# Attention with FP4 weight preparation: a short VectorE scaling step in another form, and one 128x512 subtraction moved from VectorE to GpSimd

## What was changed

The scale step (multiply by 1/6, then max with 1e-12) becomes a scalar_tensor_tensor, whose second operand is a constant tile of one column, read as a broadcast. The subtraction for the low half of a weight unit is done by GpSimd, right behind the division of the next unit, and no longer by VectorE behind p_low. VectorE waits once, at its start, for the constant.

```diff
+        w_floor = sb("w_floor", [P, 1])
...
+            nc.gpsimd.memset(w_floor[:], 1e-12).then_inc(eps_set, 1)
...
+            def weight_low(u):
+                pool.wait_ge(wT_hi, u + 1)
+                nc.gpsimd.tensor_tensor(w_l, w_q[:], w_h, ALU.subtract).then_inc(wT_lo, 1)
...
-            pool.wait_ge(eps_set, 6)
+            pool.wait_ge(eps_set, 7)
...
                 weight_divide(t + 1, 1 - a)
+                weight_low(t)
                 if past(t, 3):
                     residual(t - 3)
...
             def weight_scale(u):
                 dve.wait_ge(w_amax_done, u + 1)
                 wait_past(dve, w_out_done, u)
-                nc.vector.tensor_scalar(w_scale[:], w_amax[:], 1 / 6, 1e-12, ALU.mult, ALU.max).then_inc(w_scale_done, 1)
+                nc.vector.scalar_tensor_tensor(out=w_scale[:], in0=w_amax[:], scalar=1 / 6, in1=w_floor[:].broadcast_to([P, WBLK]),
+                                               op0=ALU.mult, op1=ALU.max).then_inc(w_scale_done, 1)
...
-            def weight_low(u):
-                dve.wait_ge(wT_hi, u + 1)
-                nc.vector.tensor_tensor(w_l, w_q[:], w_h, ALU.subtract).then_inc(wT_lo, 1)
...
+            dve.wait_ge(eps_set, 7)
             masks()
...
                 p_low(t, 0)
-                weight_low(t)
                 weight_amax(t + 2, a, j + 1)
```

More of the change, by code:

```diff
@@ L881, in first_step @@
                 weight_inverse(2, 0)
-                weight_low(0)
                 values_low(1)
```

## What the kernel has to compute

```python
def fp4_quant_dequant(x):
    xb = x.reshape(shape[:-1] + (shape[-1] // BLOCK, BLOCK))
    scale = jnp.max(jnp.abs(xb), axis=-1, keepdims=True) / 6.0
    scale = jnp.maximum(scale, jnp.float32(1e-12))
    xn = xb / scale
    idx = jnp.searchsorted(_MID, jnp.abs(xn))
    q = _GRID[idx] * jnp.sign(xn) * scale
    return q.reshape(shape)

x = x + jnp.tanh(g_xattn[0]) * _L0_xattn_ref(_layernorm(x, axis=-1), ctx_1024, mask, Wq, Wk, Wv, Wo)
# FFN: fp4_linear quantises both of its operands
x = x + jnp.tanh(g_ffn[0]) * _L0_ffn_ref(_layernorm(x, axis=-1), w_gate, w_up, w_down)
```

## Where the time went without the edit

| | |
|---|---|
| median of three runs | 1078.3 us (1078.04 to 1078.62) |
| the profiled execution | 1077.89 us, span 1076.1 us |
| busy over the span | PE 94%, PEld 50%, DVE 85%, ACT 50%, POOL 43% |
| 0 to 120 us, attention's start (of 120 us) | PE 88.8, DVE 100.3, ACT 82.9, POOL 76.0 us |
| 400 to 1076 us, FFN (of 676 us) | PE 666.6, DVE 555.5, ACT 233.5, POOL 181.8 us |

### Profiler output for the unedited kernel

The page is one execution under the profiler, slowest core; times in us unless marked ns, Lnnn a source line. Parts: engine busy times, 40 slices in busy tenths (PEclk is TensorE's granted clock), DMA queues, the critical chain, the costliest instruction groups (busy, mean ns, idle before and its releaser), DMA issues.

```text
span 1076.1 us, 19421 instructions
## 1 busy us (share of the span) xinstructions
PE 1008.0 (94%) x6372; PEld 535.9 (50%) x6372; DVE 909.7 (85%) x1544; ACT 533.2 (50%) x947; POOL 465.2 (43%) x659
## 2 busy tenths in 40 slices
PE   3878999999999797999999999999999999999998
PEld 3655555555555443444444444444444444444444
DVE  6889999999999768878888888888788878887867
ACT  4768888888888443333433343334333433343221
POOL 3668888878888433222222232233223222322120
PEclk9889999999999998999999999999999999999999
DMA  7766777777774211322232223222322232223213
GB/s 237 127 119 152 170 157 161 156 150 168 152 167 101 46 20 37 70 59 58 46 73 56 56 46 73 65 47 46 73 66 46 47 72 66 46 54 66 66 37 84
DMA packets 278867, 95.22 MB, mean 88 GB/s; under 512 B 262555, under 2 KB 265243, under 8 KB 278837
## 3 DMA queue, kind: packets, MB, share of 16 engines
q1 hardware_dynamic: 277925, 94.59, 41.1%
q10 hardware_dynamic: 912, 0.25, 0.1%
HBM read 21.71 MB, written 8.39 MB: 28 GB/s over the span
## 4 chain that ended last, share of the span: by engine, by line
PE 61%; DVE 1%; ACT 1%; POOL 1%; issue 0%; DMA 0%; SPq 0%; ACTq 0%; DVEq 0%; POOLq 0%
PE down_ps L1684 21%; PE up_ps L1661 20%; PE gate_ps L1661 20%; PE late_ps L1701 1%; DMA hTl<-h_l 0%; DVE h_neg L1500 0%; ACT squares L1346 0%; ACT z L1352 0%; DVE z_x L1456 0%; DVE h_x L1494 0%; POOL f_rstd L1293 0%; SPq L1247 0%; ACT h_h L1381 0%; ACT row L1342 0%; DVE z_amax L1442 0%
## 5 line engine op out<-in xcount | busy, mean ns | idle before, releaser
L1306 POOL TENSOR_TENSOR h_q<-h_neg,h_nscale 128x768 f32<-128x768 f32 (+1 forms) x62 | 99.8, 1610 | 323.4 <-DVE h_neg L1500 323.4
L1661 PE MATMUL gate_ps<-Fh,zTh 128*128 128x512 f16 (+1 forms) x384 | 139.4, 363 | 3.4 <-ACT silu L1369 2.3
L1369 ACT ACTIVATE silu<-gate_ps 128x512 f32<-128x512 f32 (+1 forms) x96 | 53.5, 557 | 178.5 <-PE gate_ps L1661 178.4
L1661 PE MATMUL up_ps<-Fh,zTh 128*128 128x512 f16 (+1 forms) x384 | 139.4, 363 | 2.1 <-DVE h L1477 2.1
L1661 PE MATMUL up_ps<-Fh,zTl 128*128 128x512 f16 (+1 forms) x384 | 139.4, 363 | 0.0
L1661 PE MATMUL gate_ps<-Fl,zTh 128*128 128x512 f16 (+1 forms) x384 | 139.4, 363 | 0.0
L1661 PE MATMUL gate_ps<-Fh,zTl 128*128 128x512 f16 (+1 forms) x384 | 139.4, 363 | 0.0
L1661 PE MATMUL up_ps<-Fl,zTh 128*128 128x512 f16 (+1 forms) x384 | 139.4, 363 | 0.0
L1477 DVE SCALAR_TENSOR_TENSOR h<-up_ps,silu 128x512 f32<-128x512 f32 (+1 forms) x96 | 62.1, 647 | 87.7 <-PE up_ps L1661 86.7
L1684 PE MATMUL down_ps<-Fh,hTh 128*128 128x512 f16 x341 | 130.0, 381 | 4.1 <-DMA hTl<-h_l 4.1
L1684 PE MATMUL down_ps<-Fl,hTh 128*128 128x512 f16 x341 | 130.0, 381 | 0.0
(11 more groups left out here) (222 smaller groups left out, 2484.6 us busy)
## 6 DMA issues: line engine op xcount, KB each, us to landing
w_raw<-in_units SPq DMA_DIRECT2D x33, 256.0 KB, 2.7
X<-in_x SPq DMA_DIRECT2D x32, 256.0 KB, 3.1
out_x<-X SPq DMA_DIRECT2D x32, 256.0 KB, 2.3
X<-in_Wk SPq DMA_DIRECT2D x2, 512.0 KB, 8.0
X<-in_Wq SPq DMA_DIRECT2D x2, 512.0 KB, 9.6
X<-in_Wv SPq DMA_DIRECT2D x1, 1024.0 KB, 10.6
X<-in_Wo SPq DMA_DIRECT2D x1, 1024.0 KB, 11.1
queries<-q_row SPq DMA_TRANSPOSE x64, 3.3
```

Of the source, the lines that this page charges most:

```text
L1306: nc.gpsimd.tensor_tensor(blocks(h_q[:, halves[i]]), blocks(h_neg[:, halves[i]]), block_scalars(h_nscale[:, half_blocks[i]], half_blocks[i ...
L1369: nc.scalar.activation(silu[:, i, 0:width(c)], gate_ps[i][:, 0:width(c)], ACT.Silu, scale=1 / (X_SCALE * W_SCALE)).then_inc(S["silu"], 1)
L1661: last = nc.tensor.matmul(dst[:, 0:width(c)].rearrange("p (u n) -> p u n", n=P), x[:, a, at], w[:, units + first:units + first + count, k, :],
```

## On the chip

Change in run time: +0.42%.

The changed kernel takes 1082.7 us (median of six runs, 1080.9 to 1083.4), the kernel before 1078.6 us (six runs, 1078.0 to 1079.9). The ratio is 1.0042, with a 95% interval of 1.0028 to 1.0057: the change costs 4 to 5 us (4.1 us between the medians, 4.5 us by the ratio). In the profiled executions (1083.4 and 1077.9 us) the spans differ by 5.5 us. The first matmul of the FFN stage starts at 380.20 us, against 374.80 us before, so 5.4 of the 5.5 us arise ahead of the FFN.

The account below looks back on a forecast made before the run. The prediction took the attention stage's pace to pass from VectorE to GpSimd: 3 to 5 us more over 30 steps, less 1 to 3 us given back at the start and last step, gives 2 us more, 1080.3 us, range 1071 to 1087.

Parts of the forecast that it names:

- VectorE sets the pace before: Attention stage, kernel before: VectorE is busy 220.8 of 230 us, with 9.55 us of work in each 9.94 us step.
- GpSimd's step of 8.84 us without waits, 0.64 us of it handovers between its own instructions: Attention step before: GpSimd is busy 8.2 us; 0.64 us of its idle 1.74 us is handovers, which stay.
- 1.06 to 1.27 us for the subtraction: Low half of a weight unit on GpSimd: costs between a 128x512 operation with a broadcast operand and one with two full.
- The way to the other side: GpSimd's subtraction takes about 0.8 us with float16 operands, steps 9.65 us, kernel about 1069 us; faster by over 0.2%: chance 0.3.
- A GpSimd step of 9.9 to 10.1 us, with 0.05 us of waits on top: Attention step after: GpSimd with the added subtraction takes over the pace, 0.1 to 0.2 us over the 9.94 us before.
- The scale step's new form takes 0.35 us at most, because the old one is slow: VectorE's 32-column scale step: falls from 0.68 us to at most 0.35 us, the time of a reciprocal of the same size.
- 3 to 5 us more in the middle, 1 to 3 us given back at the start and the end: Attention stage: 30 steps lose 3 to 5 us; VectorE's relief returns 1 to 3 us at the start and last step.

## Review

### Why the prediction was right, and which of its terms missed

The prediction was 1080.3 us and slower, with a chance of 0.45 for slower by over 0.2%. Measured were 1082.7 us, inside the range of 1071 to 1087, and a slowdown of 0.42%. The main cause is as forecast: the 128x512 subtraction for the low half of a weight unit takes 1.18 us on GpSimd, which with it becomes the engine that sets the attention stage's pace, with steps of 10.22 us against 9.94 us before. With this move alone the kernel took 1081.6 us, with the scale step's new form alone 1078.9 us, against 1078.2 us before. By the sum below the move would have cost next to nothing by itself. What made it a loss is 0.30 us per step in w_out, GpSimd's multiplication of 32 block scales, which now waits for a VectorE subtraction; the prediction did not have this.

- **VectorE sets the pace before.** Right in so far as VectorE hardly stood idle: it waited 2.2 us in 230 us, and with the work moved off 23.6 us. But its 9.55 us of work per step hold waits for GpSimd that the profile counts as busy time. The scale step took 0.68 us in place of 0.18, and VectorE's subtraction for the low half of the normalised rows 0.84 us on average in place of 0.68. That is 0.66 us per step, so VectorE's pace hung on where GpSimd stood. How much faster VectorE alone could have gone was not measured.
- **GpSimd's step of 8.84 us without waits, 0.64 us of it handovers between its own instructions.** Right. Its waits for w_abs and for the squares, 24.3 us in the stretch, went to zero, and the handovers stayed.
- **1.06 to 1.27 us for the subtraction.** Right: 1.16 us when undisturbed. The way to the other side, 0.8 us because of float16 operands, did not come about. The page "GPSIMD Engine Reference" of the Trainium skill, section 3.1, gives 2.6 cycles per element for two inputs, at 1.2 GHz an estimate of 1.11 us for 512 elements. The traces show more: 1.16 us with one float16 input and 1.27 us with two in float32.
- **A GpSimd step of 9.9 to 10.1 us, with 0.05 us of waits on top.** Missed by the term that it left out. 8.84 + 1.18 = 10.02. To this come 0.30 us by which w_out grew, since it now runs beside VectorE's subtraction for the normalised rows, which reads two operands in SBUF. And shift, a 128x1 operation of GpSimd, lost 0.07 us for which it had stood beside VectorE's own weight subtraction. That makes 10.25 us, and 10.22 was measured. With VectorE's subtraction cut to 16 columns, w_out took 0.30 us again, the step 9.90 us and the kernel 1075.1 us, 3.1 us less than before the change. That run also takes over 0.5 us of work per step from VectorE, which in the changed kernel already waited for others. Before, the same VectorE operation began while GpSimd's addition of the attention's result ran and ended behind it (in one step it started at 206.57 us, GpSimd was busy to 206.73 and then waited 0.86 us for ScalarE). The collision cost GpSimd nothing there; VectorE paid the 0.16 us on average named above.
- **The scale step's new form takes 0.35 us at most, because the old one is slow.** Wrong in its mechanism. The 0.68 us were a wait for the GpSimd operation under way: in each of 23 steps the scale step ended 0.03 to 0.05 us behind it. With the form alone changed it took 0.69 us and the kernel did not move. In the changed kernel it takes 0.42 us on average, for the reason that it starts later in a GpSimd operation. It is luck that this miss cost the forecast nothing: VectorE no longer set the pace.
- **3 to 5 us more in the middle, 1 to 3 us given back at the start and the end.** The first term was too small, the second about right. At the seventh step, 96 us into the run, the two kernels were 0.2 us apart. The next 25 steps took 6.7 us more (255.7 against 249.0 us), and the way from there to the FFN's first matmul 1.5 us less. All of the give-back came at the end.

So the forecast of 2 us more was 4 less 2, and the profiled executions show 6.7 less 1.3, which is 5.4 us. The distance is mostly the collision at w_out.

### What to carry to other kernels

When an operation of 32 columns takes as long as one of 512, suspect a wait: compare its end with what runs on the other engines before rewriting it. Here another form of it changed nothing, and only its place in time did. Such a wait stands in the busy time, so an engine's busy time is not all its own work.

When work moves from VectorE to a GpSimd that was idle for under a fifth of the time, add up GpSimd's step with its own handovers (here 0.64 us in 9.94), and add what it will wait for VectorE once it has no idle time left to absorb that. Look for VectorE operations with both operands in SBUF. Here one of them cost the GpSimd that set the pace 0.30 us per step, and when half of GpSimd's subtraction was left out, the wait did not go away but moved to that subtraction and the addition behind it.

### What the runs showed of the hardware

- The scale step of 128x32 takes 0.18 us as tensor_scalar and 0.19 us as scalar_tensor_tensor with a broadcast constant when no GpSimd operation is in its way. Behind GpSimd's 128x512 w_x both forms wait for its end, and by the same amount: 0.68 and 0.69 us, begun 0.63 us into a 1.27 us operation. Beside GpSimd's 128x1 rstd of 0.57 us, begun 0.15 us into it, the new form took 0.19 us and ended first.
- The wait goes both ways, and it can fall on both in one meeting: VectorE's subtraction of 0.68 us took 0.84 us behind GpSimd's w_x, and GpSimd's w_out of 0.30 us took 0.62 us behind that subtraction. In the kernel with half of the weight subtraction VectorE's took 1.03 us, and GpSimd's addition behind it 1.74 in place of 1.28 us.
- VectorE's operations with one operand in PSUM show no such effect: w_out took 0.295 to 0.297 us in all 23 steps from 120 to 350 us of the kernel before, always beside E<-score_ps, a tensor_tensor with score_ps in PSUM.
